# Turning the first rows with DMA transposes instead of TensorE, with the row loads in the same queue and the value weights first

## The edit

The rows are turned by the DMA engines. DVE subtracts the mean and multiplies by gamma (now broadcast to all partitions) in one operation, ACT scales by the inverse deviation and writes a bf16 tile XNB, and SP issues a DMA transpose of that tile into XBF. The jobs "x" are gone, the row groups become single tiles, and the value job of tile n stands LAG = 4 tiles behind the row work of tile n in the list; the first three key items are placed between the later value jobs. All row loads move to SP's queue: four ahead, then load n+4 behind turn n, with the first key weights (as float32, cast by ACT) and the tables in between. The value weights and the bilinear weights are issued first by GpSimd, and the first turn waits for them; the first query weights and second key weights are issued when all turns have landed. ACT alone evicts the first half of the values.

```diff
@@ -63,6 +63,8 @@
 PACE = (3.0, 3.0, 3.0, 3.0)
+LAG = 4
+
 SPLIT = 1.0
@@ -88,20 +90,21 @@
 def _make_plan():
     start, first, rest = [], [], []
-    start += [("ln1", 0)] + [("x", 0, ch) for ch in range(NCH)]
-    for nt in range(NNT):
-        if nt + 1 < NNT:
-            start.append(("ln1", nt + 1))
-        start += [("v", tt, 0) for tt in range(4 * nt, 4 * nt + 4)]
-        if nt + 1 < NNT:
-            start += [("x", nt + 1, ch) for ch in range(NCH)]
-
-    def quad(g):
+    between = {3: [("e", 0)], 4: [("o", 0)], 6: [("b", 0)],
+               7: [("e", 1)], 8: [("o", 1)], 10: [("b", 1)],
+               11: [("e", 2)], 12: [("o", 2)], 14: [("b", 2)]}
+    for n in range(NTC + LAG):
+        if n < NTC:
+            start.append(("ln1", n))
+        if n >= LAG:
+            start += [("v", n - LAG, 0)] + between.get(n - LAG, [])
+
+    def quad(g, begun=0):
         jobs = []
-        for i in range(5):
+        for i in range(begun, 5):
             it = 5 * g + i
             jobs += [("e", it), ("o", it)]
-            if i > 0:
+            if i > begun:
                 jobs.append(("b", it - 1))
         return jobs
@@ -118,7 +121,7 @@
                 8: [("n", "k", 2 * g + 1), ("sq", "q0", g)],
                 11: [("n", "q0", g)], 13: [("nd", g)]}
-    start += quad(0) + weave(quad(1), guard(0))
+    start += quad(0, 3) + weave(quad(1), guard(0))
     for g in range(2, NQD):
         extra = guard(g - 1)
         extra[10] = [("ch", g - 2)]
...
@@ -266,9 +269,15 @@
     PB += [A(f"PB{i}", [128, 1024], BF16, offset=139264 + 2048 * (i - 4))
            for i in range(4, 2 * NPV)]
-    XTL = [A(f"XTL{i}", [128, 1024], F32, offset=32768 + 4096 * i) for i in range(12)]
+    XTL = [A(f"XTL{i}", [128, 1024], F32, offset=155648 + 4096 * i) for i in range(4)]
     XTL += [A(f"XTL{i}", [128, 1024], F32,
-              offset=(196608, 200704, 188416, 192512)[i - 12]) for i in range(12, 16)]
+              offset=(73728, 77824, 90112, 94208)[i - 4]) for i in range(4, 8)]
+    XTL += [A(f"XTL{i}", [128, 1024], F32, offset=32768 + 4096 * (i - 8))
+            for i in range(8, 16)]
+    XNB = [A(f"XNB{i}", [128, 1024], BF16, offset=(135168, 137216, 176128, 178176)[i])
+           for i in range(4)]
+    GAMB = A("GAMB", [128, 1024], F32, offset=200704)
+    WKF = A("WKF", [128, 2048], F32, offset=57344)
     WVB = A("WVB", [128, 4096], BF16, offset=81920)
     WK = [A(f"WK{i}", [128, 2048], BF16, offset=131072 + 4096 * i) for i in range(2)]
@@ -281,8 +290,8 @@
     TROT += [[A(f"TROT1{i}", [128, 512], F32, offset=32768 + 4096 * i + 1024)
               for i in range(4)]]
-    WBB = [A(f"WBB{x}", [128, 512], BF16, offset=32768 + 4096 * 4 + 1024 + 1024 * x)
-           for x in range(2)]
+    TROTE = [A(f"TROTE{i}", [128, 512], F32, offset=180224 + 2048 * i) for i in range(4)]
+    WBB = [A(f"WBB{x}", [128, 512], BF16, offset=204864 + 1024 * x) for x in range(2)]
     WF = [A(f"WF{i}", [128, 4096], BF16, offset=8192 * i) for i in range(4)]
     WO = [A(f"WO{h}", [128, 4096], BF16, offset=147456 + 8192 * h) for h in range(2)]
...
@@ -353,6 +361,11 @@
             return LAST_LOADS[i][0]
         return WO[i] if i < 2 else WF[i % 4]
+    def rotary(it):
+        if it == 1:
+            return TROTE
+        return TROT[it % 2 if it < NIS else 0]
+
     def ytile(tt, h=None):
         if h is None:
             return Y[:, 1024 * tt:1024 * tt + 1024]
...
@@ -436,12 +453,47 @@
         @block.sync
         def sync_program(y):
-            for dst, src in ((GAMC, gam_h), (MURC, mur_h), (MUKC, muk_h)):
+            def load_x(n):
+                y.dma_start(out=XTL[n][:], in_=xres_h[128 * n:128 * n + 128, :]
+                            ).then_inc(s_x[n], 16)
+
+            def load_table(nt):
+                y.dma_start(out=TAB[nt][:], in_=tab_h[nt]).then_inc(s_tab[nt], 16)
+
+            def turn(n):
+
+                y.wait_ge(a_ap, n + 1)
+                dst = XBF[:].rearrange("p (c n) -> p c n", c=NCH)
+                y.dma_start_transpose(out=dst[:, :, 128 * n:128 * n + 128],
+                                      in_=XNB[n % 4][:]).then_inc(s_xt[n % 4], 16)
+
+            load_x(0)
+            y.dma_start(out=GAMB[:], in_=gam_h[:].partition_broadcast(128)
+                        ).then_inc(s_gam, 16)
+            load_x(1)
+            load_x(2)
+            load_x(3)
+            y.wait_ge(s_wbb, 32)
+            y.wait_ge(s_wv[0], 16)
+            for n in range(NTC):
+                turn(n)
+                if n + 4 < NTC:
+                    if n + 4 == 14:
+                        y.wait_ge(c_w, 1)
+                    load_x(n + 4)
+                if n == 1:
+                    y.dma_start(out=WKF[:], in_=wk_h[0]).then_inc(s_wkf, 16)
+                elif n == 2:
+                    load_table(0)
+                elif n == 6:
+                    load_table(1)
+                elif n == 10:
+                    load_table(2)
+                elif n == 13:
+                    load_table(3)
+            for dst, src in ((MURC, mur_h), (MUKC, muk_h)):
                 y.dma_start(out=dst[:], in_=src[:]).then_inc(s_const, 16)
             y.dma_start(out=IDF[:], in_=idf_h[:]).then_inc(s_idf, 16)
-            y.wait_ge(s_x[15], 16)
-            for nt in range(NNT):
-                y.dma_start(out=TAB[nt][:], in_=tab_h[nt]).then_inc(s_tab[nt], 16)
             def load_residual(i):
                 j, h, tt = i // 8, i % 8 // 4, i % 4
...
@@ -540,6 +586,8 @@
                 g.wait_ge(l_ve, s + 1)
                 g.tensor_tensor(out=RS[b][:], in0=RS[b][:], in1=NHALF[:],
                                 op=ALU.pow).then_inc(l_rs, 1)
+                if s < NTC:
+                    return
                 g.wait_ge(l_rs, s + 1)
                 g.tensor_scalar(out=NM[b][:], in0=MV[b][:, 0:1], scalar1=RS[b][:],
                                 op0=ALU.mult, scalar2=-1.0,
@@ -548,21 +596,14 @@
             def on(job):
                 kind = job[0]
                 if kind == "ln1":
-                    nt = job[1]
-                    for n in range(4 * nt, 4 * nt + 4):
-                        deviation(n)
-                    if nt == 0:
-                        load_x(2)
-                        load_x(3)
-                    elif nt == 1:
-                        g.wait_ge(s_x[15], 16)
-                        load_wk(0)
-                    elif nt == 2:
+                    n = job[1]
+                    deviation(n)
+                    if n == NTC - 1:
+                        for i in range(4):
+                            g.wait_ge(s_xt[i], 64)
+                        g.dma_start(out=WQ[0][:], in_=wq_h[0]).then_inc(s_wq[0], 16)
                         load_wk(1)
-                        g.dma_start(out=WQ[0][:], in_=wq_h[0]).then_inc(s_wq[0], 16)
-                        g.wait_ge(x_mm, 16)
-                        for x in range(2):
-                            g.dma_start(out=WBB[x][:], in_=wb_h[x]).then_inc(s_wbb, 16)
+                        g.wait_ge(c_po, 4)
                         for qd in range(1, NQD):
                             g.dma_start(out=WQ[qd][:], in_=wq_h[qd]).then_inc(s_wq[qd], 16)
                         g.dma_start(out=QT[:].rearrange("p (c n) -> p c n", c=NCH)[:, :, 1536:],
...
@@ -662,13 +703,13 @@
                 g.tensor_tensor(out=cs(QT, blk % NPR, blk // NPR), in0=OST[:], in1=RSP[:],
                                 op=ALU.mult).then_inc(f_ntt, 1)
-            load_x(0)
+            g.wait_ge(s_x[0], 16)
             g.dma_start(out=WVB[:], in_=wv_h[0]).then_inc(s_wv[0], 16)
-            load_x(1)
+            for x in range(2):
+                g.dma_start(out=WBB[x][:], in_=wb_h[x]).then_inc(s_wbb, 16)
             g.memset(NHALF[:], -0.5).then_inc(s_pool, 1)
             g.memset(HALF[:], 0.5).then_inc(s_pool, 1)
             g.wait_ge(s_pool, 2)
-            g.wait_ge(s_const, 48)
             for job in START:
                 on(job)
             for u in range(0, NU, NPV):
@@ -688,23 +729,24 @@
         def act_program(s):
             def normalise(st_i, tt):
-                s.wait_ge(l_nm, st_i + 1)
+                s.wait_ge(l_nm, st_i - NTC + 1)
                 s.activation(out=ytile(tt), in_=ytile(tt), func=AF.Identity,
                              scale=RS[st_i % 4][:], bias=NM[st_i % 4][:]).then_inc(d_ap, 1)
             def on(job):
                 kind = job[0]
                 if kind == "ln1":
-                    for n in range(4 * job[1], 4 * job[1] + 4):
-                        s.wait_ge(l_nm, n + 1)
-                        s.activation(out=XTL[n][:], in_=XTL[n][:], func=AF.Identity,
-                                     scale=RS[n % 4][:], bias=NM[n % 4][:]).then_inc(a_ap, 1)
-                elif kind == "x" and job[2] % 2 == 0:
-                    _, nt, ch = job
-                    s.wait_ge(x_mm, INDEX[job] + 1)
-                    s.mul(out=cs(XBF, ch, nt), in_=bank(job),
```

(122 more changed lines are left out.)

6 lines of the change are left out of this document (1 added, 5 removed).

## What the kernel has to compute

```python
def attn(x, gamma, Wq, Wkv, W_bilinear, Wo):        # x: 2048 x 1024 per core, 16 heads of 64
    mu = jnp.mean(x, axis=-1, keepdims=True)
    var = jnp.var(x, axis=-1, keepdims=True)
    xn = (x - mu) / jnp.sqrt(var + LN_EPS) * gamma
    q = xn @ Wq
    k, v = jnp.split(xn @ Wkv, 2, axis=-1)
    ...
    q = apply_rotary(q, cos, sin) * DHEAD ** (-0.5)
    k = apply_rotary(k, cos, sin)
    kt = jnp.einsum('bhnd,hde->bhne', k, W_bilinear)
    attn = jax.nn.softmax(jnp.einsum('bhid,bhjd->bhij', q, kt), axis=-1)
    out = jnp.einsum('bhij,bhjd->bhid', attn, v)
    ...
    return out @ Wo

x = _layernorm(x + attn(x, ...), axis=-1)
x = _layernorm(x + ffn(x, ...), axis=-1)            # token mix, sigmoid gate, squared relu
```

## The kernel as it stood

| quantity | value |
|---|---|
| time, median of 3 runs (lowest to highest) | 965.48 us (964.66 to 969.58) |
| the profiled execution's own time; its span on the slowest core | 968.43 us; 966.8 us |
| spans of the 8 cores | 958.1 to 966.8 us |
| busy PE / ACT / DVE / GpSimd | 88% / 67% / 56% / 33% |
| mean granted TensorE clock of the slowest core | 0.935 of full speed |
| DMA: bytes moved | 75.46 MB, 78 GB/s over the span |

### One profiled run, no edit

One profiled execution on the slowest core, in us unless ns is written; L12 is line 12 of the kernel. 1 busy time (PEld: TensorE's weight loads), 2 busy tenths in 40 slices (PEclk: granted clock), 3 DMA queues, 4 the chain that ended last, 5 costly groups with the idle time before them and its releaser, 6 DMA issues.

```text
span 966.8 us, 22258 instructions; the slowest of 8 cores (958.1 to 966.8 us)
## 1 busy us (share of the span) xinstructions
PE 848.5 (88%) x7296; PEld 357.9 (37%) x7296; DVE 545.9 (56%) x990; ACT 647.7 (67%) x687; POOL 316.6 (33%) x407
## 2 busy tenths in 40 slices
PE   3889999899998978879999788899989889996693
PEld 2553333233433323333343233344333334432341
DVE  3653566434565634777345476644647674567743
ACT  3451333467776798787888789788887978881212
POOL 5332555300236432437301223321122342122422
PEclk9878888799999999999999999999999999999897
DMA  8894110000031343610413652042364408528002
GB/s 213 254 224 65 34 35 13 13 1 4 13 64 48 77 109 71 129 28 2 90 23 89 164 120 46 2 88 33 85 159 120 89 7 169 100 77 173 1 2 87
DMA packets 24915, 75.46 MB, mean 78 GB/s; under 512 B 5352, under 2 KB 10856, under 8 KB 20072
## 3 DMA queue, kind: packets, MB, share of 16 engines
q0 software_dynamic: 9536, 48.50, 26.2%
q1 hardware_dynamic: 15272, 25.54, 8.2%
HBM read 101.55 MB, written 8.39 MB: 114 GB/s over the span
## 4 chain that ended last, share of the span: by engine, by line
PE 66%; DVE 11%; issue 10%; ACT 8%; POOL 3%; DMA 1%; DVEq 0%; ACTq 0%; POOLq 0%
PE psO L1268 10%; PE psA L1245 6%; ACT PB L758 6%; PE psB L1245 5%; PE psG L1203 5%; PE psL L1278 4%; PE psF L1215 4%; PE psG L1142 3%; PE psG L1092 3%; PE psF L1142 3%; DVE RSP L1001 2%; PE psB L1142 2%; PE psF L1124 2%; PE psF L1092 2%; DVE BNS L786 2%
## 5 line engine op out<-in xcount | busy, mean ns | idle before, releaser
L758 ACT ACTIVATE PB<-psA,CVEC 128x1024 bf16<-128x1024 f32 x256 | 288.0, 1125 | 125.7 <-PE psA L1245 124.4
L758 ACT ACTIVATE PB<-psB,CVEC 128x1024 bf16<-128x1024 f32 x256 | 286.8, 1120 | 0.0
L1268 PE MATMUL psO<-PB,VT 128*32 128x512 bf16 x2048 | 142.8, 394 | 4.8 <-DVE OST L988 3.0
L1245 PE MATMUL psB<-QT,KTT 64*128 64x512 bf16 x512 | 100.9, 386 | 31.5 <-ACT PB L758 31.4
L582 POOL TENSOR_TENSOR EO<-TROT,TROT 128x512 bf16<-128x512 f32 x64 | 80.0, 1271 | 108.3 <-DVE TROT L856 105.8
L1245 PE MATMUL psA<-QT,KTT 64*128 64x512 bf16 x512 | 101.9, 394 | 10.5 <-ACT PB L758 8.4
L662 POOL TENSOR_TENSOR QT<-OST,RSP 128x512 bf16<-128x512 f32 x31 | 40.7, 1314 | 152.8 <-DVE RSP L1001 152.8
L1001 DVE COPY RSP<-RCP 32x256 f32<-32x256 f32 x256 | 84.3, 329 | 8.2
L1278 PE MATMUL psL<-PB,ONES 128*32 128x256 bf16 x2048 | 83.8, 279 | 0.0
L1268 PEld LDWEIGHTS psO<-PB,VT 128*32 128x32 bf16 x2048 | 43.8, 96 | 68.9 <-issue 46.2
L1278 PEld LDWEIGHTS psL<-PB,ONES 128*32 128x32 bf16 x2048 | 56.3, 99 | 34.1 <-issue 3.8
(11 more groups left out here) (278 smaller groups left out, 1250.2 us busy)
## 6 DMA issues: line engine op xcount, KB each, us to landing
XTL<-xres POOLq DMA_DIRECT2D x16, 512.0 KB, 15.4
XRES<-xres SPq DMA_DIRECT2D x32, 256.0 KB, 4.5
out<-Y SPq DMA_DIRECT2D x16, 512.0 KB, 2.8
WF<-wr POOLq DMA_DIRECT2D x7, 1024.0 KB, 9.8
WF<-wvf POOLq DMA_DIRECT2D x7, 1024.0 KB, 9.2
WF<-wkf POOLq DMA_DIRECT2D x6, 1024.0 KB, 12.2
WF<-wo POOLq DMA_DIRECT2D x6, 1024.0 KB, 12.0
TAB<-tab SPq DMA_DIRECT2D x4, 1024.0 KB, 16.5
```

The costliest lines, as they stand in the source:

```text
L758: s.activation(out=PB[u % (2 * NPV)][:], in_=SBANK[u % 2][:], func=AF.Exp, scale=f32(0.125), bias=CVEC[:, blk:blk + 1]).then_inc(f_exp, 1)
L1245: ins = t.matmul(SBANK[u % 2][:, 512 * hh:512 * hh + 512], KTT[64 * hh:64 * hh + 64, 2048 * pr + 128 * kc:2048 * pr + 128 * kc + 128], QT[ ...
L1268: t.matmul(PSO[32 * q:32 * q + 32, :], VT[:, lo:lo + 32], PB[u % (2 * NPV)][:, 512 * (q // 2):512 * (q // 2) + 512], start=(kc == 0), stop ...
```

## On the chip

Run time went down by 0.58%.

The kernel after took 961.05 us (median of 11 runs) beside 965.22 us of the kernel before on the same chip. The ratio is 0.9942, with a 95% interval of 0.9921 to 0.9962, so the change is 0.6% faster, about 5.6 us. The ratio leaves out two slow executions of after (973 and 984 us), whose slowest cores had a mean granted clock of 0.91 to 0.94 over the whole run. The profiled execution of after took 956.01 us and is the fastest of its eleven, while that of before took 968.43 us, above its median. The two profiles therefore show a larger gap (spans of 966.8 and 954.5 us) than the runs do.

A forecast was written before the change was run, and what follows sets the result against it. The prediction took the supply of turned rows to bind after the change: about 80 us, a 2 or 3 us wait and about 85 us of items put attention near 169 us instead of 181.6, giving 954 us, range 938 to 990.

The forecast's parts named there:

- TensorE bounds the start of the kernel before from 18 us on: Start, before attention at 181.6 us: TensorE turns rows from 18.1 us on, hardly stops and sets the time.
- its 27 us of transposes: Start, on TensorE: the 128 turns cost about 27 us, which the change takes off TensorE.
- The price itself: Row turns on TensorE: eight take 1.71 us, so 128 cost about 27 us.
- the turned rows arrive last, near 80 us: Start, supply of turned rows: about 19 MB at 225 GB/s, or near 4 us a tile through one queue, about 80 us.
- 2 or 3 us lie between the last turn and the remaining items: After the last turn: a wait of 2 or 3 us for query and second key weights, issued only then.
- the sum: Start: supply about 80 us, a wait of 2 or 3 us, 17 items about 85 us; attention begins near 169 us.
- 17 items take about 85 us behind it: Between the last turn and attention: 17 key items remain, about 4.9 us each, about 85 us.
- nothing later changes: From attention to the end: nothing is changed, so some 11 or 12 us of gain come through.
- a turn could hold the queue 6 us and cost 50 us: Load queue: a DMA transpose holding it 6 us puts the last turn near 150 us, kernel about 1018 us; slower: 0.28.

## Afterwards

### Why the size was missed, and where the gain came from

**The main cause of the measured outcome.** The gain of 0.6% is the difference of two larger effects. First, in the kernel before the slowest cores run the start at a granted clock of 0.81 of full speed; the kernel after shows that level on none of the 16 cores of its two profiles. In one execution of the kernel before, four cores ran the start near full clock and began attention at 166.3 us in the mean, with spans of 940.7 to 947.5 us; the other four ran it at 0.81 and began at 180.2 us, with spans of 959.5 to 964.1 us. So 0.81 costs 14 us in the start and 3 us behind it. Second, the kernel after begins attention at 176.0 us in the mean on the same chip: 4 us better than a core of before at 0.81, but 10 us worse than one at full clock. Those 10 us lie in the supply of turned rows and behind it: the last turn landed at 87.0 us and not near 80, and 11.2 us and not 2 or 3 passed before the remaining items. 17 us won and 10 us lost leave about 7 us by this sum, beside 5.6 us measured. Where the kernel before ran as a whole in 951.0 us, on another chip, two variants of the change that differ from it only in the order of loads took 1.0107 and 1.0113 times that. The unchanged kernel after was not run on that chip.

**That TensorE bounds the start of the kernel before from 18 us on, so that its 27 us of transposes are the thing to take away: this reading of the trace failed.** TensorE was busy there for most of the time, but up to 66 us the chain of waits leaves it three times for some 10 us (24 to 34, 41 to 51 and 56 to 66 us), for the statistics on DVE, the inverse deviation on GpSimd and the normalisation on ACT of the next rows. Three pieces of it, each right ahead of transposes (start us, duration us, what):

```profile
32.84 1.25 ACT XTL L700
49.43 1.25 ACT XTL L700
64.92 1.25 ACT XTL L700
```

Only behind the last of them, from 66.3 us on, can less TensorE work move the start, and no more than 5.5 us of transposes stand there (to 71.8 us). The test is the kernel before with three of four transposes left out and nothing put in their place, some 20 us of TensorE work: its last normalisation began at 60 to 62 us instead of 62 to 65 us, and attention at 170 to 171 us, where full-clock cores of the kernel before begin it at 166.3 us. It took 955.3 us and was 1.5% faster than a before with cores at 0.81 (967.1 us), but 0.5% slower than a before at full clock (951.0 us). Its TensorE stood at half clock for 20 to 29 us between 20 and 175 us, against 7 to 17 us on the full-clock cores of the kernel before. The price itself was near: the 128 transposes were busy for 26.5 us. But the 1.71 us for eight were read at 37 us, where the granted clock was 0.50; at 0.81 (54.4 us) four took 0.53 us. Much of the 26.5 us was thus paid at half clock, beside waits. The prediction did not ask which wait ends last once the work is gone, nor what the clock does in the time set free.

**That the turned rows arrive last, near 80 us: right in kind, 7 us too early.** The last turn landed at 87.0 us. TensorE waited 37 us for landings up to there, 25 us of them before its first matmul at 24.9 us, because the first turn stood behind the value and bilinear weights until 21.3 us.

**That 2 or 3 us lie between the last turn and the remaining items: of the terms of the sum this one was the most wrong.** They were 11.2 us (87.0 to 98.2 us). GpSimd was made to wait for all turns and then to issue six DMAs before it could rotate item 2. TensorE, which takes its jobs in order, stood 5.5 us for that rotation at 88 to 94 us, with the value matmuls of the last row tile behind it, and ran these and the next group of 8 at half clock, in 3.5 and 2.6 us instead of 1.73 each. The order of the work on GpSimd was in the diff and was overlooked.

**That 17 items take about 85 us behind it: 79.5 us.** They ran at a granted clock of 0.99 and not at 0.81, which gives 4.67 us an item instead of 4.9, with 6 us of waits for rotations on GpSimd in them. A full-clock core of the kernel before took 89.3 us for 20, or 4.47 us. The clock was no part of the prediction: these 5.5 us are luck, and they hid part of the miss. So the sum was 87.0 + 11.2 + 79.5 = 177.7 us and not 169 us on the profiled core.

**That nothing later changes: not quite.** From the beginning of attention to the end the cores of the kernel after took 777.5 us in the mean, those of before at 0.81 took 781.5 us on the same chip, and that level lasted into the attention loop (granted clock 0.89 from 170 to 240 us on one of these cores).

**That a turn could hold the queue 6 us and cost 50 us: it did not.** A turn landed 3.0 to 10.2 us after its issue, median 5.3 us, but several were in flight. Turning only a quarter of the data moved attention by 1.6 us, loading rows eight ahead by 0.6 us, and moving the weights behind the rotation by 2.7 us; these three together, with the wait of the first turn gone as well (not run alone), by 10.7 us, for a time of 948.8 us. The supply and the order around it hold the start back, but even that start, with three quarters of the turning left out, at 165.3 us, is only 1 us ahead of the full-clock cores of the kernel before (166.3 us). One wait can hide another: with the weights moved behind the rotation, TensorE stood for the first query weights instead, which landed 7.5 us after their issue.

**The clock.** A TensorE that waits pays twice. From 24 to 96 us the kernel after had a mean granted clock of 0.86, made of stretches at full clock (2.4 GHz) and at half clock (1.2 GHz) behind waits. With the value products made twice, 27 us of useless work that fills the waits, the granted clock there was 1.00, and attention began only 3.5 us later, for a time of 962.4 us. The Trainium skill, "TensorE: Matmul & The Clock Gate", section "What's actually happening", says that the clock is gated down to half by default and that activity releases it; the trace agrees, with 8 matmuls in 3.5 us behind the wait at 88 to 94 us.

The level of 0.81 first appeared on the cores of the kernel before at 44 to 60 us, was broken by stretches at half clock, and ended at 205 to 222 us. The Trainium skill, "TensorE: Matmul & The Clock Gate", section "Seeing it yourself", tells of a peak-current limit that takes a whole die to 13/16 of its clock when three of its cores run dense matmuls. The level agrees (0.81). The rest does not agree here: in one execution cores 2 and 3 stood at 0.81 and cores 0 and 1 of the same die at full clock, and with the value products made twice all eight cores were busy for 136 to 141 of 155 us without it. With the rows of the kernel after loaded eight ahead, and no float32 transposes at all, all four cores of one die showed it, for 3.7 to 8.7 us. What brings the level is not settled. Leaving out most of the float32 transposes was enough to avoid it, on a chip where the kernel before had it; whether their type, their place or the sum of the work does it was not tried.

### What to carry to other kernels

Ask of every engine-time saving which wait ends last once it is gone, and look at the in-order lists of all engines behind it: one wait placed early in GpSimd's list held TensorE for 5.5 us. An engine that is busy nearly all the time need not be what the chain of waits goes through. Compare cores by their granted clock before comparing kernels: with the metric on the slowest core, a change can win by keeping its clock up and begin its main loop later than the old kernel at full clock. Where several waits end close together, relieve them together before calling any of them harmless.

### What the runs showed of the hardware

- The granted clock differs between cores of one execution of one program: 0.98 on core 1 and 0.81 on core 2 from 72 to 170 us, with attention beginning at 164.9 and 180.1 us. The time also differs between chips: the same kernel took 951.0 us on one, with a mean granted clock of 0.96 to 0.98 over the run on every core in ten of twelve executions, and 967 to 968 us on two others.
- A 128x128 float32 transpose on TensorE took 0.21 us where the granted clock was 0.50 (eight in 1.71 us), 0.13 us at 0.81 (four in 0.53 us) and 0.11 to 0.17 us at full clock (four in 0.44 to 0.68 us), so a price read from one stretch does not hold in the next.
- A DMA transpose of a 128x1024 bf16 tile from SBUF to SBUF moves in packets of 256 bytes. The trace of the kernel after has 16,384 of them with a mean of 24.6 ns, so 16,384 x 24.6 ns / 16 engines = 25.2 us for 4.19 MB, or 166 GB/s, in which rows of 4096 bytes (mean 214 ns on the same queue, 306 GB/s by the same sum) were loaded beside them. The Trainium skill, "DMA: Bandwidth & Descriptors", section "Latency and other measured facts", has 261 GB/s for a transpose whose middle dimension is not contiguous; here it was less, and the measurement decides.
- Issuing one such transpose took SyncE 1.2 us at least and 3.2 us at most on the slowest core of the kernel after:

```profile
L467 SPq DMA_TRANSPOSE XBF<-XNB x16: 1233/1367/3220, 21.2 to 83.9; - x16
```

The columns are least, median and longest issue in ns, and the first and last start in us.
